# Decoder layers on one core: stack loads issued right behind the stores, quantisation finished on ScalarE, a wait of the output product moved by six matmuls

## The chip, the core and the metric

The kernel runs on one core of a Trainium2 chip. The metric is device time in microseconds (us) for the whole program. Three runs of the kernel before gave a median of 1149.07 us (1145.9 to 1154.97).

## The reference

The input is x, 16 batches of 256 tokens by 256 channels, and a context of the same shape. Three sub-layers follow one another, each ending in a layer norm of the residual sum:

```python
qkv = x @ W_attn + b_attn            # 16 heads of 16 channels, rotary by head index, causal softmax
x   = layernorm(x + softmax(q k^T / 4, causal) v @ W_proj + b_proj)
q, k, v = x @ Wq + bq, ctx @ Wk + bk, ctx @ Wv + bv      # 16 heads of 64 channels
x   = layernorm(x + softmax(q k^T / 8 + alibi, causal) v @ Wo + bo)
x_scale = max(max|x|, 1e-6) / 127    # per token
x_q = clip(round(x / x_scale), -128, 127).astype(int8)
x   = layernorm(x + (x_q @ weight_q^T) * x_scale * weight_scale + bias)
```

## The kernel before

The program is written by hand, engine by engine, with semaphores between them; nothing is reordered by a scheduler. Each engine runs the same sequence of **bodies**, i = -1 to 17, and a body has 32 **steps**. Steps 0 to 15 of body i are the 16 heads of the first attention of batch i; steps 16 to 31 are the 16 heads of the second attention of batch i-1. Beside them, at fixed steps, the table UNITS places the projections of other batches, the layer norms and the quantised product of batch i-2.

One head passes like this. TensorE (PE) computes the scores of two heads at every even step, VectorE (DVE) masks them and takes the row maxima, ScalarE (ACT) takes the exponentials and their sums, TensorE transposes them, VectorE copies them out, and TensorE multiplies by the values. TensorE computes the scores of a pair only once the maxima of all heads ahead are taken (`wait(pe, max_ready, n)`), since there are two score banks.

**Stacks.** The first attention runs on q and k split in three bf16 parts. GpSimd and ScalarE produce the parts at steps 12 to 17 of body i for batch i+1. SyncE's queue (SP) stores them to DRAM, q's and k's, 384 KB each (`store_parts`, L459), and loads them back in stacked order, six DMAs of 128 KB for q_st and six for k_st (`load_stack`, L471). TensorE waits for all twelve at step 0 of the next body.

**Reciprocals.** The sums of the exponentials are inverted and transposed by VectorE (`invert`), for all 16 heads of the first attention at step 16 and for groups of four heads of the second at steps 20, 24, 28 and 0. SP stores the result in four small DMAs (`store_recip`, L438) and, once they have landed, reads it back spread over partitions (`spread_recip`, L450), in eight DMAs for the first attention and two of 128 KB for a group of the second. VectorE then divides the output bank by it (`divide_values`, L889): at step 21 for the first attention, at steps 25, 29, 1 and 5 for the groups that begin at step 16, 20, 24 and 28. They are called groups 16, 20, 24 and 28 here. Each division stands in VectorE's order ahead of the next masks.

**Order on SP.** SP issues its DMAs strictly in the order of its `body`, and a wait in front of one holds all that follow. `store_recip` of a group waits for its transpose, `spread_recip` for its stores to have landed.

**Quantisation** of batch i-2: VectorE multiplies x2 by the inverse scale and adds 12582912 to round (`divide`, step 15), then subtracts and clips below (L845) and clips above with output in bf16 (L847) at step 16. TensorE transposes the result at step 18 (unit xqT, L1060).

**Output product** of batch i-2: `o2_piece` at steps 6 to 9 of TensorE, four pieces of 12 matmuls (four chunks of channels by three products). GpSimd splits each divided group in two halves (L550, L552), and y2_split counts these operations, two for each group; piece 1 needs groups 24 and 28.

## Time and profile before

| | us |
|---|---|
| median of 3 runs | 1149.07 |
| profiled execution, its own time | 1153.01 |
| its span (first to last instruction) | 1150.9 |
| TensorE busy | 1001.0 (87%) |
| VectorE busy | 841.9 (73%) |
| ScalarE busy | 708.0 (62%) |
| GpSimd busy | 366.5 (32%) |

The mean granted clock of TensorE is 0.969 of full speed. The durations below come from the one profiled execution, whose time is 3.9 us above the median. In a row of the timeline the numbers are the start in us from the span's start and the duration; "x6" is the count of instructions merged in that row; a bracket gives the idle time of the engine ahead of it and what ended it.

### The profile page before, as it was taken

How to read it: one execution, taken by the hardware profiler on the slowest of the kernel's cores; microseconds unless marked ns; L12 is line 12 of the kernel's file. 1: busy time of each engine (PE TensorE's matmuls, PEld its weight loads, DVE VectorE, ACT ScalarE, POOL GpSimd, SP SyncE). 2: the span in 40 equal slices, each digit the busy share in tenths (PEclk: the TensorE clock that was granted, in tenths of full speed). 3: DMA queues.
4: the chain of work that ended last, by engine and by line, in shares of the span. 5: the costliest groups of instructions: out<-in, count | busy, mean ns of one | idle time of the engine just before them, and what ended most of it. 6: DMA issues, size and time to landing. Idle time of an engine off the chain costs nothing.

```text
span 1150.9 us, 27514 instructions
## 1 busy us (share of the span) xinstructions
PE 1001.0 (87%) x8728; PEld 833.4 (72%) x8728; DVE 841.9 (73%) x3363; ACT 708.0 (62%) x2608; POOL 366.5 (32%) x407
## 2 busy tenths in 40 slices
PE   3468989898999989899998999899899989989882
PEld 3357677776977778787877778687777878777752
DVE  3835767777687777878787787778678787878583
ACT  3637657675666766576675767576576657666350
POOL 2030314333242433324242433324143332322321
PEclk9789999999999999999999999999999999999996
DMA  8643441606144350715244170714416071431010
GB/s 265 97 73 49 79 80 54 115 8 115 47 80 89 65 104 11 118 42 105 63 75 93 39 130 8 115 47 76 93 45 124 10 117 34 92 58 30 28 39 18
DMA packets 121455, 84.27 MB, mean 73 GB/s; under 512 B 17632, under 2 KB 109920, under 8 KB 121312
## 3 DMA queue, kind: packets, MB, share of 16 engines
q1 hardware_dynamic: 120880, 82.51, 36.2%
q8 instruction: 71, 1.16, 0.5%
q14 instruction: 72, 0.59, 0.2%
q10 hardware_dynamic: 432, 0.01, 0.0%
HBM read 65.17 MB, written 17.30 MB: 72 GB/s over the span
## 4 chain that ended last, share of the span: by engine, by line
PE 55%; DMA 16%; DVE 10%; SPq 9%; issue 5%; POOL 3%; ACT 2%; DVEq 0%; POOLq 0%; ACTq 0%
PE proj_bank L991 15%; PE probsT_bank L1116 9%; PE out_bank L1148 7%; DMA recip_dram<-recip_t 7%; PE proj_bank L999 7%; PE proj_bank L1079 6%; DMA k_st<-parts_dram 6%; PE score_bank L1105 5%; SPq L471 4%; DVE masked L856 3%; PE score_bank L1098 3%; DMA recip<-recip_dram 3%; SPq L438 2%; DVE probsT L895 2%; SPq L450 2%
## 5 line engine op out<-in xcount | busy, mean ns | idle before, releaser
L703 ACT ACTIVATE probs<-masked,neg_max 128x128 f32<-128x128 f32 (+1 forms) x1024 | 457.4, 450 | 298.0 <-DVE neg_max L856 295.0
L895 DVE COPY probsT<-probsT_bank 128x384 f32<-128x384 f32 x512 | 260.2, 548 | 66.0 <-PE probsT_bank L1116 65.0
L1116 PE MATMUL probsT_bank<-ident,probs 128*128 128x128 f32 x1536 | 221.4, 280 | 5.4 <-ACT probs L703 3.8
L856 DVE CUSTOM_DVE_ANT_0 masked<-score_bank,mask 128x128 f32<-128x128 f32 (+1 forms) x512 | 152.1, 353 | 85.6 <-PE score_bank L1098 81.9
L1116 PEld LDWEIGHTS probsT_bank<-ident,probs 128*128 128x128 f32 x1536 | 174.9, 143 | 30.8 <-issue 15.4
L703 ACT ACTIVATION_READ_ACCUMULATOR probs<-masked,neg_max 128x1 f32 x1024 | 196.8, 192 | 0.0
L856 DVE CUSTOM_DVE_ANT_0 masked<-score_bank,rel_mask 128x128 f32<-128x128 f32 (+1 forms) x512 | 152.2, 351 | 42.1 <-PE score_bank L1105 39.4
L1148 PE MATMUL out_bank<-probsT,v 128*32 128x256 f32 (+3 forms) x2048 | 146.5, 333 | 23.0 <-DVE probsT L895 23.0
L1148 PEld LDWEIGHTS out_bank<-probsT,v 128*32 128x32 f32 (+1 forms) x2048 | 92.4, 124 | 80.9 <-DVE probsT L895 31.7
L1105 PE MATMUL score_bank<-k,q 64*128 64x128 f32 (+1 forms) x1024 | 118.5, 350 | 2.2 <-DVE neg_max L856 2.0
L550 POOL CAST y2T_h<-recip 128x512 fp32r<-128x512 f32 x64 | 39.9, 624 | 247.7 <-DVE recip L889 247.7
L1098 PE MATMUL score_bank<-k_st,q_st 96*128 96x128 bf16 (+1 forms) x512 | 66.8, 255 | 51.4 <-DMA k_st<-parts_dram 47.2
L526 POOL TENSOR_SCALAR ln_v<-ln_mv 128x2 f32<-128x2 f32 x48 | 10.5, 219 | 275.3 <-DVE ln_mv L786 275.3
L1079 PE MATMUL proj_bank<-wo_h,y2T_h 128*128 128x256 f32 x256 | 77.6, 303 | 23.6 <-POOL y2T_l L552 23.6
L1105 PEld LDWEIGHTS score_bank<-k,q 64*128 64x128 f32 x1024 | 67.0, 186 | 28.8 <-issue 19.2
L856 DVE DVE_READ_ACCUMULATOR2_ANT neg_max<- 128x1 f32 x1024 | 84.1, 82 | 0.2
L552 POOL TENSOR_TENSOR y2T_l<-recip,y2T_h 128x512 fp32r<-128x512 f32 x64 | 81.7, 1277 | 5.1
L1098 PEld LDWEIGHTS score_bank<-k_st,q_st 96*128 96x128 bf16 x512 | 37.8, 100 | 62.5 <-issue 50.4
L991 PE MATMUL proj_bank<-x1T_h,wq_h 128*128 128x256 f32 x256 | 80.9, 316 | 1.7 <-ACT q L692 0.9
L991 PE MATMUL proj_bank<-cT_h,wk_h 128*128 128x256 f32 x256 | 77.1, 301 | 1.0 <-ACT q L692 0.9
L692 ACT ACTIVATE q<-proj_bank,bq_c 128x256 f32<-128x256 f32 x128 | 53.4, 469 | 39.2 <-PE proj_bank L991 39.1
L991 PE MATMUL proj_bank<-x1T_l,wq_h 128*128 128x256 f32 x256 | 75.2, 294 | 0.0
(118 smaller groups left out, 2201.2 us busy)
## 6 DMA issues: line engine op xcount, KB each, us to landing
recip<-recip_dram SPq DMA_DIRECT2D x128, 128.0 KB, 3.1
parts_dram<-parts SPq DMA_DIRECT2D x32, 384.0 KB, 3.7
q_st<-parts_dram SPq DMA_DIRECT2D x96, 128.0 KB, 5.0
k_st<-parts_dram SPq DMA_DIRECT2D x96, 128.0 KB, 5.1
xT_raw<-in_xT SPq DMA_DIRECT2D x16, 256.0 KB, 3.1
x_in<-in_x SPq DMA_DIRECT2D x16, 256.0 KB, 2.8
cT_raw<-in_cT SPq DMA_DIRECT2D x16, 256.0 KB, 4.4
recip<-recip_dram SPq DMA_DIRECT2D x128, 32.0 KB, 1.9
```

The lines of the kernel that those rows point to most:

```text
L552: nc.gpsimd.tensor_tensor(y2T_hl[1][:, p:p + 2], y, y2T_hl[0][:, p:p + 2].bitcast(f32), ALU.subtract).then_inc(y2_split, 1)
L692: done = nc.scalar.activation(dst[:, p], pb[:, n * T:(n + 1) * T], ACT.Identity, bias=bias[:, p:p + 1])
L703: done = nc.scalar.activation(probs[:, t % HEAD_SLOTS, lo:hi], masked[:, t % 2, lo:hi], ACT.Exp, bias=neg_max[:, t % 2, q:q + 1], scale=-1 ...
L856: done = nc.vector.tensor_tensor_reduce(out=masked[:, t % 2, lo:hi], in0=score_bank[t % 2][:, lo:hi], in1=(mask1 if kind == 1 else rel_mas ...
L895: nc.vector.tensor_copy(probsT[:, copy_slot(t)], probsT_bank[t % 2][:, 0:SC]).then_inc(turned_copied, 1)
L991: done = nc.tensor.matmul(pb[:, n * T:(n + 1) * T], w_hl[w][:, k, col:col + P], src_hl[s][:, k], start=(m == 0), stop=(m == len(steps) - 1))
L999: done = nc.tensor.matmul(out_ap, src_hl[s][:, k, q * P:(q + 1) * P], w_hl[w][:, k, lo:hi], start=(m == 0), stop=(m == len(steps) - 1))
L1079: done = nc.tensor.matmul(proj_bank[bank_n][:, q * C:(q + 1) * C], y2T_hl[s][:, k, q * P:(q + 1) * P], wo_hl[w][:, k], start=(half == 0 an ...
L1098: done = nc.tensor.matmul(score_bank[e][:, lo:hi], q_st[:, h + e, q * P:(q + 1) * P], k_st[:, h + e, 0:hi - lo], start=True, stop=True)
L1105: done = nc.tensor.matmul(score_bank[e][:, lo:hi], q2[r:r + D2, h // 2, q * P:(q + 1) * P], k2[r:r + D2, h // 2, 0:hi - lo], start=True, s ...
L1116: done = nc.tensor.transpose(probsT_bank[t % 2][:, c * P:(c + 1) * P], probs[:, t % HEAD_SLOTS, c * P:(c + 1) * P], ident[:])
L1148: done = nc.tensor.matmul(ob[r:r + m, col + lo:col + T], v, probsT[:, copy_slot(t + g - h), plo:phi], start=opens and kt == 0, stop=closes ...
```

## The change

It has three parts. SP loads q_st right behind the stores of the parts, ahead of the store and spread of group 16, and k_st behind that spread, ahead of the store and spread of group 20. VectorE's quantisation becomes a multiply with a clip above (step 15) and a clip below with the rounding constant added (L845's place, step 16); the last operation, the subtraction of the constant with output in bf16, moves to ScalarE, behind the exponentials of step 17. TensorE's piece 1 of the output product waits for three groups at its start and for the fourth after six of its twelve matmuls.

```diff
@@ -492,14 +493,14 @@
                 if there(i + 1):
                     store_parts(i, 0)
                     store_parts(i, 1)
+                if there(i + 1):
+                    load_stack(i, 0)
                 store_recip(i, 16)
                 spread_recip(i, 16)
                 if there(i + 1):
-                    load_stack(i, 0)
+                    load_stack(i, 1)
                 store_recip(i, 20)
                 spread_recip(i, 20)
-                if there(i + 1):
-                    load_stack(i, 1)
                 if there(i - 2):
...
@@ -693,6 +695,11 @@
+            def take_integers(b):
+
+                act.wait_ge(xq_steps, 4 * b + 3)
+                nc.scalar.activation(xq[:], x_div[:], ACT.Identity, bias=minus_round[:, 0:1]).then_inc(xq_steps, 1)
+
             def body(i):
                 for t in range(STEPS):
                     if head := head_of(i, t):
@@ -704,6 +711,8 @@
                         done.then_inc(probs_ready, 1)
+                    if t == 17 and there(i - 2):
+                        take_integers(i - 2)
                     for what in units_at(i, t):
                         unit(i, what)
@@ -836,15 +845,13 @@
                 for q in range(QT):
-                    nc.vector.tensor_scalar(x_div[:, q], x2[:, q], x_inv[:, q:q + 1], ROUND, ALU.mult, ALU.add
+                    nc.vector.tensor_scalar(x_div[:, q], x2[:, q], x_inv[:, q:q + 1], 127.0, ALU.mult, ALU.min
                                             ).then_inc(xq_steps, 1)
 
             def quantise(b):
 
                 dve.wait_ge(xq_steps, 4 * b + 2)
-                nc.vector.tensor_scalar(x_div[:], x_div[:], ROUND, -128.0, ALU.subtract, ALU.max).then_inc(xq_steps, 1)
-                dve.wait_ge(xq_steps, 4 * b + 3)
-                nc.vector.tensor_scalar(xq[:], x_div[:], 127.0, None, ALU.min).then_inc(xq_steps, 1)
+                nc.vector.tensor_scalar(x_div[:], x_div[:], -128.0, ROUND, ALU.max, ALU.add).then_inc(xq_steps, 1)
@@ -1073,9 +1080,11 @@
                 if m == 1:
-                    pe.wait_ge(y2_split, 8 * (i - 2) + 8)
+                    pe.wait_ge(y2_split, 8 * (i - 2) + 6)
                 steps = [(k, w, s) for k in range(half * chunks, (half + 1) * chunks) for w, s in PRODUCTS]
                 for n, (k, w, s) in enumerate(steps):
+                    if m == 1 and n == len(steps) // 2:
+                        pe.wait_ge(y2_split, 8 * (i - 2) + 8)
                     done = nc.tensor.matmul(proj_bank[bank_n][:, q * C:(q + 1) * C],
```

The first place where rows move is SP's queue from the stores of the parts to the last stack load of a body. Before, with the DMA's destination and source, its partitions by elements, and the semaphores it waits for:

```order
L459 DMA parts_dram<-parts 128x6x256 [waits stacks_loaded,parts_ready] x2
L438 DMA recip_dram<-recip_t 8x32 [waits recip_turned]
L438 DMA recip_dram<-recip_t 8x32 x3
L450 DMA recip<-recip_dram 64x512 [waits y2_split,recip_stored1]
L450 DMA recip<-recip_dram 64x512
L471 DMA q_st<-parts_dram 16x16x256 [waits scores_ready,parts_stored_q]
L471 DMA q_st<-parts_dram 16x16x256 x5
L438 DMA recip_dram<-recip_t 8x32 [waits recip_turned]
L438 DMA recip_dram<-recip_t 8x32 x3
L450 DMA recip<-recip_dram 64x512 [waits y2_split,recip_stored1]
L450 DMA recip<-recip_dram 64x512
L471 DMA k_st<-parts_dram 16x16x256 [waits scores_ready,parts_stored_k]
```

The same place in the changed kernel:

```order
L460 DMA parts_dram<-parts 128x6x256 [waits stacks_loaded,parts_ready] x2
L472 DMA q_st<-parts_dram 16x16x256 [waits scores_ready,parts_stored_q]
L472 DMA q_st<-parts_dram 16x16x256 x5
L439 DMA recip_dram<-recip_t 8x32 [waits recip_turned]
L439 DMA recip_dram<-recip_t 8x32 x3
L451 DMA recip<-recip_dram 64x512 [waits y2_split,recip_stored1]
L451 DMA recip<-recip_dram 64x512
L472 DMA k_st<-parts_dram 16x16x256 [waits scores_ready,parts_stored_k]
L472 DMA k_st<-parts_dram 16x16x256 x5
L439 DMA recip_dram<-recip_t 8x32 [waits recip_turned]
L439 DMA recip_dram<-recip_t 8x32 x3
L451 DMA recip<-recip_dram 64x512 [waits y2_split,recip_stored1]
```

Each stack load has moved ahead of one store and one spread: the reciprocals of group 16 now stand behind q_st, those of group 20 behind k_st. Everything behind the second spread of group 20 (the store of the output, groups 24 and 28) keeps its order.

The second place is ScalarE around the exponentials of steps 16 to 18. Before:

```order
L703 ACTIVATE probs,sums<-masked,neg_max 128x128 [waits turned,max_ready]
L703 ACTIVATE probs,sums<-masked,neg_max 128x256
L703 ACTIVATE probs,sums<-masked,neg_max 128x128 [waits turned,max_ready]
L703 ACTIVATE probs,sums<-masked,neg_max 128x256
L684 COPY xqT<-proj_bank 128x512 [waits proj_full0]
```

The same place in the changed kernel:

```order
L710 ACTIVATE probs,sums<-masked,neg_max 128x128 [waits turned,max_ready]
L710 ACTIVATE probs,sums<-masked,neg_max 128x256
L701 ACTIVATE xq<-y_out,minus_round 128x512 [waits xq_steps]
L710 ACTIVATE probs,sums<-masked,neg_max 128x128 [waits turned,max_ready]
L710 ACTIVATE probs,sums<-masked,neg_max 128x256
L686 COPY xqT<-proj_bank 128x512 [waits proj_full0]
```

One operation is added between the exponentials of steps 17 and 18; the copy of the transposed integers keeps its place.

The third place is VectorE at step 16, behind the masks of the two heads. Before:

```order
L872 RECIPROCAL recip_h<-sums 128x2x4x2 [waits probs_ready]
L879 STREAM_TRANSPOSE recip_t<-recip_h 128x32 [waits recip_h_ready]
L845 TENSOR_SCALAR y_out<-y_out 128x512 [waits xq_steps]
L847 TENSOR_SCALAR xq<-y_out 128x512 [waits xq_steps]
L895 COPY probsT<-probsT_bank 128x384 [waits pv_done,turned] x2
```

The same place in the changed kernel:

```order
L879 RECIPROCAL recip_h<-sums 128x2x4x2 [waits probs_ready]
L886 STREAM_TRANSPOSE recip_t<-recip_h 128x32 [waits recip_h_ready]
L854 TENSOR_SCALAR y_out<-y_out 128x512 [waits xq_steps]
L902 COPY probsT<-probsT_bank 128x384 [waits pv_done,turned] x2
L863 ISA masked,neg_max<-score_bank,rel_mask 128x128 [waits scores_ready,probs_ready]
```

One operation is gone between the transpose of the reciprocals and the two copies.

## Rows read from the trace of the kernel before

**Rows 1.** The waits of PE: consumer, what it waited for, us in total, times, longest.
```profile
PE score_bank L1098 <- DMA k_st<-parts_dram: 47.2, 15, 12.6
PE proj_bank L1079 <- POOL y2T_l L552: 23.6, 16, 5.9
PE out_bank L1148 <- DVE probsT L895: 23.0, 22, 1.5
```

**Rows 2.** Timeline of SP's queue in one body: start, us, line, DMA, count.
```profile
589.88 0.96 SPq L459 DMA_DIRECT2D parts_dram<-parts  x2
...
595.88 2.99 SPq L471 DMA_DIRECT2D q_st<-parts_dram  x6
...
605.23 1.09 SPq L450 DMA_DIRECT2D recip<-recip_dram  x2
606.42 2.98 SPq L471 DMA_DIRECT2D k_st<-parts_dram  x6
```

**Rows 3.** Timeline of PE in the same body and at the next step 0.
```profile
584.87 1.40 PE L1148 MATMUL out_bank<-probsT,v 128*32 128x256 f32 x28 [1.46 <-DVE probsT L895]
...
615.82 0.49 PE L1098 MATMUL score_bank<-k_st,q_st 96*128 96x128 bf16 x4 [2.94 <-DMA k_st<-parts_dram]
```

**Rows 4.** Timeline of DVE there: divisions of groups 16 and 20, then L803.
```profile
601.67 0.68 DVE L889 TENSOR_TENSOR recip<-out_bank,recip 128x512 f32<-128x512 f32 x1
...
609.98 0.68 DVE L889 TENSOR_TENSOR recip<-out_bank,recip 128x512 f32<-128x512 f32 x1
...
611.88 0.68 DVE L803 TENSOR_TENSOR x1T_l<-proj_bank,x1T_h 128x512 fp32r<-128x512 f32 x1
```

**Rows 5.** Timeline of SP's queue, first and last of 14 such stores of parts.
```profile
125.83 0.96 SPq L459 DMA_DIRECT2D parts_dram<-parts  x2
...
986.14 0.96 SPq L459 DMA_DIRECT2D parts_dram<-parts  x2
```

**Rows 6.** Timeline of PE, step 0 behind the first and the last of these.
```profile
152.04 0.80 PE L1098 MATMUL score_bank<-k_st,q_st 96*128 96x128 bf16 x4 [4.70 <-DMA k_st<-parts_dram]
...
1013.19 0.49 PE L1098 MATMUL score_bank<-k_st,q_st 96*128 96x128 bf16 x4 [2.72 <-DMA k_st<-parts_dram]
```

**Rows 7.** Timeline of SP's queue in body 0, a load right behind the stores.
```profile
75.25 0.96 SPq L459 DMA_DIRECT2D parts_dram<-parts  x2
78.08 1.34 SPq L471 DMA_DIRECT2D q_st<-parts_dram  x3
```

**Rows 8.** DMA issues on the page: KB each, median us to landing.
```profile
parts_dram<-parts SPq DMA_DIRECT2D x32, 384.0 KB, 3.7
```

**Rows 9.** Chain of waits: start, us, what; a piece of the product, a store's landing.
```profile
501.45 1.41 PE proj_bank L1079 x12
...
1119.97 1.34 DMA recip_dram<-recip_t
```

**Rows 10.** Timeline of SP's queue, a store right behind q_st.
```profile
795.22 3.35 SPq L471 DMA_DIRECT2D q_st<-parts_dram  x6
798.61 1.35 SPq L438 DMA_DIRECT2D recip_dram<-recip_t  x4
804.36 1.09 SPq L450 DMA_DIRECT2D recip<-recip_dram  x2
```

**Rows 11.** Timeline of SP's queue, a store right behind k_st.
```profile
872.16 2.98 SPq L471 DMA_DIRECT2D k_st<-parts_dram  x6
...
881.15 1.09 SPq L450 DMA_DIRECT2D recip<-recip_dram  x2
```

**Rows 12.** Timeline of DVE, a division that waited for the spread of rows 11.
```profile
884.61 0.69 DVE L889 TENSOR_TENSOR recip<-out_bank,recip 128x512 f32<-128x512 f32 x1 [1.24 <-DMA recip<-recip_dram]
```

**Rows 13.** Groups by line: busy us, mean ns, idle before.
```profile
L847 DVE TENSOR_SCALAR xq<-y_out 128x512 bf16<-128x512 f32 x16 | 20.1, 1256 | 0.6
...
L714 ACT CAST parts<-qk 128x512 bf16<-128x512 f32 x32 | 20.8, 649 | 4.5 <-POOL qk L559 4.5
```

**Rows 14.** Windows: PE busy and granted clock, DMA share, GB/s.
```profile
616.00:620.00 4.00, 4.00 (x24) 0.57 0.22 66
```

2 lines of the change are left out of this document (added).

## The prediction

> **What bounds the kernel now.** I read the page's busy shares first: TensorE 87%, VectorE 73%, so TensorE's own work or what interrupts it sets the time. Next its waits [rows 1]. Three kinds stand out: step 0 of a body waits for the stacks (47.2 us in 15, of which 12.6 us are the start-up; 34.6 us in the 14 bodies that follow), piece 1 of the output product waits for GpSimd's last split (23.6 us in 16), and the values' product waits for VectorE's copies (23.0 us in 22, about 1.4 us in each body behind the quantisation).
>
> Then the timeline of one body on SP, TensorE and VectorE [rows 2 to 4]. I count from P, the start of the stores of the parts, here 589.88. SP reaches P when it has issued the eight spreads of the first attention. They follow VectorE's transpose at step 16, which stands ahead of the quantisation in VectorE's order, so no part of the change moves P within its body. In this body q_st is loaded at P+6.0 and k_st at P+16.5, and TensorE starts step 0 at P+25.9 after 2.94 us of idle. VectorE divides group 16 at P+11.8 and group 20 at P+20.1, without waiting at either. Over the 14 bodies that have both reciprocals and stacks (P from 125.83 to 986.14, step 0 from 152.04 to 1013.19 [rows 5, 6]; first and last give 26.2 and 27.1) step 0 comes at P+25.8 on average, and the last spread before k_st, not data or compute, decides when k_st starts.
>
> **The stack loads.** Each load moves ahead of one store and one spread; six DMAs of 128 KB each are issued either way. The question is what the reciprocals pay, since they now stand behind the stacks.
>
> 1. q_st waits for q's parts to be stored. In body 0 the load already stands right behind the stores and starts 2.83 us after P [rows 7]; the median landing of all these stores is 3.7 us [rows 8]. I take 2.8 (the same order of DMAs as in the change) and keep 3.7 as the upper bound. So q_st starts at P+2.8 rather than P+6.0.
> 2. Group 16's store now follows q_st directly. A small store with nothing ahead lands 1.34 us after its issue [rows 9], but not here: in [rows 10] four stores were issued right behind q_st, and the spread that waits for them started 9.1 us after q_st's first DMA; in [rows 2] it was 9.35 us. In all 14 bodies it is 8.4 to 10.1 us, 9.3 on average, whether the store was issued at once or 1 to 2 us later. So the landing follows the drain of the stack ahead. Spread 16 starts at P+2.8+9.3 = P+12.1.
> 3. k_st follows that spread's issue (605.23 to 606.42: 1.2 us [rows 2]): P+13.3, 3.8 us earlier than the 14 bodies' average of P+17.1. The stack would be there at about P+22.2.
> 4. Group 20's store now stands behind k_st. A store behind k_st landed 9.0 us after k_st's first DMA in [rows 11]. I take 9.3 as for q_st: spread 20 at P+22.6.
> 5. From a spread's issue to the division that waited for it: 3.46 us [rows 11, 12]. Group 16 can be divided at P+15.6, against P+12.2 on average now; group 20 at P+26.1, against about P+20.5. **Both divisions become waits of VectorE**, and the masks of the next heads stand behind them.
> 6. VectorE needs 1.90 us from the start of the division of group 20 through the masks of steps 30 and 31 (609.98 to 611.88 [rows 4]), and TensorE may not start step 0 before these maxima. Step 0: P+26.1+1.9 = P+28.0.
>
> So step 0 moves from P+25.8 to P+28.0: **2.2 us later in each of 14 bodies, +31 us**, although the stacks themselves arrive 3.6 us earlier. What is late next: the reciprocals of group 20 where it was k_st. Groups 24 and 28 and the store of the output keep their order behind this, and by then no stack is in flight; I cost them at nothing. If their cover were gone, each would cost its excess over one step of some 2 us.
>
> **The quantisation.** VectorE loses L847, 1.26 us a body [rows 13]; its other two operations keep their sizes. ScalarE gains one of the same size, 0.65 us by the nearest cast of 512 columns from f32 to bf16 [rows 13], between two exponentials, beside VectorE's copies; it fits since TensorE transposes the integers a step later. The copies come 1.3 us earlier and most of TensorE's 1.4 us wait goes [rows 3]. But 13 of these waits lie in the bodies 2 to 14, in the stretch that steps 1 to 6 above bound from outside, and P does not move: TensorE would only arrive earlier at VectorE's new waits. Counted at nothing there. Its cover is that wait; without it the part is worth up to 1.4 us a body, 18 us. Body 15, without stacks, and the serial tail get about 0.6 us each: -1 us.
>
> **The output product.** Six matmuls of piece 1 run ahead of the last split: half of 1.41 us [rows 9], 0.7 us, less than the wait it eats (1.0 us or more in nearly all 16). From there to P TensorE has work without a stop except the wait behind the quantisation, so it carries through: 16 x 0.7 = **-11 us**. Bounds 0 and -11.
>
> **Clock.** After 7 of the 14 stalls at step 0 the granted clock stood at half (1.2 GHz) for some time; in [rows 14] it was 0.57 over 4 us, 1.7 us of work. All of these followed waits of 2.5 us or longer, and others as long were followed by none. The new waits are smaller pieces (about 2 us at step 28, 1 at step 30, 2 at step 0), with more idle in all. I take no change; bounds -12 us (all gone) and +12 us (in every body).
>
> **The sum.** +31 -11 -1 = +19 us. The profiled execution would go from 1153.0 to 1172; against the median of the runs, 1149.07, it gives **1168 us**. A measurement of this kernel can tell about 1% from no change.
>
> **Rivals.**
>
> *The small stores are not held up* (faster). Then group 16's store, issued at P+5.8 to P+7.1, lands 1.34 us later, k_st starts near P+10 and is there at P+19, group 20 can be divided about P+19 where it is wanted about then, and TensorE bounds the stretch by itself: step 0 at P+25.8 less 2.5 us (its average wait for k_st) less 1.4 us (behind the quantisation). That is -3.9 x 14 = -55, with the product -11, the clock -12 and the tail -1: 1070 us. Against it stand all 14 landings of step 2; for it, that in none of them the stack had been issued right behind the stores of the parts. The Trainium skill (DMA: Bandwidth & Descriptors, Anatomy of one DMA) has a fixed cost of about 2 us and a term by bytes, and by that alone a store of a few KB would be there in 2 us and this case would hold. The same page (Queues, rings and completion order) says that a semaphore's increment lands only behind every earlier write of its DMA engine, which speaks for the forecast. Chance 0.10.
>
> *Late, but by less.* The point from which it decides is step 0 at P+25.8. If the two landings take 8.4 us each, the shortest of the 14, and the rest stands, step 0 comes at P+26.2: +6 -11 -1 = -6, 1143 us, within 1%. Between that and P+27.4 lie 1143 to 1160 us. Chance 0.22. If the drain is shorter still (the store behind q_st no longer meets the traffic of the spread issued just ahead of it) and the clock's loss goes, 1100 to 1137 us; chance 0.10.
>
> *Later still.* q's parts take the median 3.7 us (+0.9 x 14 = +13) or the clock falls in every body (+12): 1180 to 1193 us. This goes with the forecast's mechanism. Chance 0.13.
>
> *The change does not move the loads* can be excluded by the order of the rows; the gain in k_st's start is bounded by step 1 to 3.
>
> **Chances.** The forecast itself 0.45 (1160 to 1180). Slower by over 1% (above 1160.6): 0.45+0.13 = 0.58. Within 1%: 0.22. Faster (below 1137.6): 0.20. The range of 1130 to 1190 leaves out the fast rival, most of the case between 1100 and 1137, and the end of the slow one, together about 0.2.
>
> **What would show it.** In the trace after, VectorE's division L889 of groups 16 and 20 waits for the spread, 3 to 5 us each, in 14 bodies, and these waits head VectorE's list (step 5). SP's gap from q_st's first DMA to spread 16 is 9 us, and the same from k_st to spread 20 (2, 4). TensorE's wait for k_st is nearly gone, and its waits for VectorE's maxima at steps 28 and 0 have come in its place (6). The wait at the values' product behind the quantisation is gone, that for the last split is some 0.7 us shorter. The forecast is wrong if group 20's reciprocals arrive before P+24, or if the interval from step 0 to P changes by more than 1 us.

## The result and the profile after

The changed kernel takes **1197.5 us** (median of 4 runs, 1187.64 to 1200.11) against 1149.4 us before, a ratio of **1.040 [1.033, 1.047]**: 48 us slower. The forecast was 1168 us with a range of 1130 to 1190, so the sign was right and the time was outside the range. The profiled execution took 1200.11 us with a span of 1198.3, against 1153.0 and 1150.9 before.

The page of the kernel after, parts 1 and 4 (busy time of each engine; shares of the chain that ended last):

```profile
PE 1032.1 (86%) x8728; PEld 851.8 (71%) x8728; DVE 835.5 (70%) x3347; ACT 716.1 (60%) x2624; POOL 364.0 (30%) x408
...
PE 33%; DMA 26%; SPq 19%; DVE 11%; issue 5%; POOL 3%; ACT 2%; DVEq 0%; POOLq 0%
```

Before, the chain was TensorE to 55%, DMA to 16% and SP's queue to 9%. Now DMA and SP's queue together have 45%: the body has become a chain of transfers. TensorE's busy time grew by 31 us with the same 8728 matmuls, and its mean granted clock fell from 0.969 to 0.955. VectorE gave up 16 operations that took 20.1 us [rows 13], but its busy time fell by only 6.4 us (841.9 before).

Waits of the kernel after (consumer, what it waited for, us in total, times, longest):

```profile
DVE recip L896 <- DMA recip<-recip_dram: 114.4, 37, 6.7
...
PE score_bank L1114 <- DVE neg_max L863: 39.2, 24, 4.2
PE score_bank L1107 <- DVE neg_max L863: 22.6, 15, 2.8
PE out_bank L1157 <- DVE probsT L902: 20.4, 30, 1.0
...
PE proj_bank L1088 <- POOL y2T_l L554: 15.1, 17, 4.9
PE score_bank L1107 <- DMA k_st<-parts_dram: 13.9, 1, 13.9
```

The last line answers to the first of [rows 1]: of TensorE's waits for k_st only the start-up's is left. In their place stand waits for VectorE's maxima, 61.8 us in 39, and these in turn hang on the first line: VectorE waits for the spread reciprocals 114.4 us in 37, where before it was 23.7 us in 18. The wait for the last split fell from 23.6 to 15.1 us. The wait for VectorE's copies, which was to go, is still there: 20.4 us in 30 against 23.0 in 22.

SP's queue in the body whose P is 612.59, and VectorE's divisions of groups 16 and 20 and TensorE's step 0 there (they answer to [rows 2 to 4]):

```profile
612.59 0.96 SPq L460 DMA_DIRECT2D parts_dram<-parts  x2
615.42 2.83 SPq L472 DMA_DIRECT2D q_st<-parts_dram  x6
618.28 1.35 SPq L439 DMA_DIRECT2D recip_dram<-recip_t  x4
624.89 1.09 SPq L451 DMA_DIRECT2D recip<-recip_dram  x2
626.08 4.42 SPq L472 DMA_DIRECT2D k_st<-parts_dram  x6
630.55 1.36 SPq L439 DMA_DIRECT2D recip_dram<-recip_t  x4
635.85 1.09 SPq L451 DMA_DIRECT2D recip<-recip_dram  x2
```

```profile
629.26 0.69 DVE L896 TENSOR_TENSOR recip<-out_bank,recip 128x512 f32<-128x512 f32 x1 [4.57 <-DMA recip<-recip_dram]
...
639.41 0.69 DVE L896 TENSOR_TENSOR recip<-out_bank,recip 128x512 f32<-128x512 f32 x1 [2.14 <-DMA recip<-recip_dram]
```

```profile
641.26 0.51 PE L1107 MATMUL score_bank<-k_st,q_st 96*128 96x128 bf16 x4 [1.61 <-DVE neg_max L863]
```

q_st starts at P+2.83 and k_st at P+13.5. Group 16 is divided at P+16.7 after a wait of 4.57 us, group 20 at P+26.8 after 2.14, and TensorE starts step 0 at P+28.7. That is the forecast's chain, member for member. The means over the 14 bodies, in us from P:

| | before | forecast | after | after, constant last |
|---|---|---|---|---|
| q_st starts | 6.67 | 2.8 | 3.01 | 2.98 |
| spread 16 | 5.44 | 12.1 | 12.51 | 12.04 |
| k_st starts | 17.12 | 13.3 | 13.70 | 13.36 |
| division of group 16 | 12.11 | 15.6 | 16.99 | 16.31 |
| spread 20 | 15.93 | 22.6 | 23.43 | 22.47 |
| division of group 20 | 20.62 | 26.1 | 27.23 | 26.15 |
| step 0 | 25.80 | 28.0 | 29.15 | 28.00 |
| from step 0 to the next P | 40.47 | 39.8 | 40.24 | 39.65 |

The last column is an experiment below that differs from the changed kernel in one thing, where a constant of 4 bytes a partition lies. It agrees with the forecast within 0.1 us at step 0, so the 1.15 us by which step 0 came too late hang on that constant; in the time it is about half of the miss of 29.5 us (below).

The spans can be added up: to the first P +3.2 us (125.83 to 129.05), from P to step 0 3.35 x 14 = +47, from step 0 to P -0.23 x 13 = -3, the rest nearly nothing; together +47.4. Forecast were +31 and -9 for the two middle ones and -1 for the tail.

### The profile page after: what moved, and what is told of

Read it like the earlier page. It is cut to its first block, busy times and chain, and to the rows that moved or that the text cites. A ratio compares the mean times of both kernels' runs of the same rounds, so it can differ in the third digit from the quotient of the medians.

```text
span 1198.3 us, 27515 instructions
## 1 busy us (share of the span) xinstructions
PE 1032.1 (86%) x8728; PEld 851.8 (71%) x8728; DVE 835.5 (70%) x3347; ACT 716.1 (60%) x2624; POOL 364.0 (30%) x408
## 4 chain that ended last, share of the span: by engine, by line
PE 33%; DMA 26%; SPq 19%; DVE 11%; issue 5%; POOL 3%; ACT 2%; DVEq 0%; POOLq 0%
DMA recip_dram<-recip_t 14%; PE proj_bank L998 13%; DMA recip<-recip_dram 7%; SPq L472 7%; SPq L451 6%; PE proj_bank L1088 5%; PE probsT_bank L1125 5%; DVE masked L863 5%; SPq L439 4%; DMA parts_dram<-parts 3%; PE out_bank L1157 3%; PE score_bank L1107 2%; DVE probsT L902 2%; POOL y2T_l L554 2%; PE score_bank L1114 2%
## 5 line engine op out<-in xcount | busy, mean ns | idle before, releaser
L1125 PE MATMUL probsT_bank<-ident,probs 128*128 128x128 f32 x1536 | 226.9, 284 | 5.3 <-ACT probs L710 3.3
L1125 PEld LDWEIGHTS probsT_bank<-ident,probs 128*128 128x128 f32 x1536 | 178.3, 145 | 34.8 <-issue 21.1
L1157 PE MATMUL out_bank<-probsT,v 128*32 128x256 f32 (+3 forms) x2048 | 146.6, 333 | 20.5 <-DVE probsT L902 20.4
L1114 PE MATMUL score_bank<-k,q 64*128 64x128 f32 (+1 forms) x1024 | 122.2, 358 | 39.4 <-DVE neg_max L863 39.2
L896 DVE TENSOR_TENSOR recip<-out_bank,recip 128x512 f32<-128x512 f32 x64 | 44.0, 687 | 114.5 <-DMA recip<-recip_dram 114.4
L1107 PE MATMUL score_bank<-k_st,q_st 96*128 96x128 bf16 (+1 forms) x512 | 66.4, 254 | 36.7 <-DVE neg_max L863 22.6
L1088 PE MATMUL proj_bank<-wo_h,y2T_h 128*128 128x256 f32 x256 | 79.1, 309 | 15.1 <-POOL y2T_l L554 15.1
L998 PE MATMUL proj_bank<-x1T_h,wq_l 128*128 128x256 f32 x256 | 75.0, 293 | 0.0
```

The costliest lines, as they stand in the source:

```text
L998: done = nc.tensor.matmul(pb[:, n * T:(n + 1) * T], w_hl[w][:, k, col:col + P], src_hl[s][:, k], start=(m == 0), stop=(m == len(steps) - 1))
L1088: done = nc.tensor.matmul(proj_bank[bank_n][:, q * C:(q + 1) * C], y2T_hl[s][:, k, q * P:(q + 1) * P], wo_hl[w][:, k], start=(half == 0 an ...
L1107: done = nc.tensor.matmul(score_bank[e][:, lo:hi], q_st[:, h + e, q * P:(q + 1) * P], k_st[:, h + e, 0:hi - lo], start=True, stop=True)
L1114: done = nc.tensor.matmul(score_bank[e][:, lo:hi], q2[r:r + D2, h // 2, q * P:(q + 1) * P], k2[r:r + D2, h // 2, 0:hi - lo], start=True, s ...
L1125: done = nc.tensor.transpose(probsT_bank[t % 2][:, c * P:(c + 1) * P], probs[:, t % HEAD_SLOTS, c * P:(c + 1) * P], ident[:])
L1157: done = nc.tensor.matmul(ob[r:r + m, col + lo:col + T], v, probsT[:, copy_slot(t + g - h), plo:phi], start=opens and kt == 0, stop=closes ...
```

## The experiments

### The three parts alone

**e1_old_order** is the changed kernel with SP's old order:

```diff
                     store_parts(i, 1)
-                if there(i + 1):
-                    load_stack(i, 0)
                 store_recip(i, 16)
                 spread_recip(i, 16)
                 if there(i + 1):
-                    load_stack(i, 1)
+                    load_stack(i, 0)
                 store_recip(i, 20)
                 spread_recip(i, 20)
+                if there(i + 1):
+                    load_stack(i, 1)
```

> The changed kernel with SP's old order (q_st behind the spread of group 16, k_st behind that of group 20); quantisation and output product as changed. Theory A, the order alone makes it slow: the median of before (1149) less 0.7 us x 16 for the output product and 1 us for the tail, so 1135 to 1142 us, step 0 still waiting for k_st at P+25.8. Rival B, the operation added on ScalarE or the split wait carries a part of the slowdown: 1152 us or more. Rival C, the quantisation's 1.4 us a body is worth something too once the order is old: 1120 to 1130 us.

Measured: 1158.21 us, 1.012 [1.007, 1.016], in rival B's range. Two parts that were to save 12 us cost 11 by the medians and 13 by the ratio. One of them costs something that the sum does not have.

**e2_only_order** is the kernel before with SP's new order alone.

> The kernel before with SP's new order alone. Theory A: slower than the changed kernel by the 0.7 us x 16 that the output product is missing, or as slow as it where that gain is swallowed by a half clock: 1195 to 1210 us; VectorE waits at the divisions of groups 16 and 20, 5 and 2 us in each of 14 bodies. Rival B (ScalarE or the split wait carries a part): 1165 to 1185 us.

Measured: 1192.15 us, 1.041 [1.037, 1.045], just under theory A's range and far above rival B's. Step 0 stands at P+28.12 and the interval from it to P at 40.50, both as forecast for this part. The profiled span grew by 36.8 us (1187.7), of which 2.32 x 14 = 32.5 lie between P and step 0; the medians differ by 45 (1147.14 us for the kernel before, run beside it).

**e3_only_o2** is the kernel before with the output product's wait split (6 at the start of piece 1, 8 at its seventh matmul).

> The kernel before with the wait of the output product split alone. As predicted 16 x 0.7 us less: 1138 us. Rival D, the gain does not reach P, the start of the stores of the parts, because the wait returns elsewhere between steps 7 and 16 or because the clock falls at other places: 1146 to 1151 us.

Measured: 1135.33 us, 0.990 [0.987, 0.994], 11.8 us faster. The row of this kernel's waits for the last split:

```profile
PE proj_bank L1081 <- POOL y2T_l L552: 10.9, 16, 3.7
```

It was 23.6 us in 16 [rows 1], so 0.79 us less each time, and 16 x 0.7 had been forecast.

**e4_only_quant** is the kernel before with the quantisation's part alone: ScalarE's last step, VectorE's two operations, and the constant `minus_round`, placed where the change has it.

> The kernel before with the quantisation finished by ScalarE alone. Forecast's reading: TensorE's 1.4 us wait behind the quantisation goes, and step 0 then waits 1.4 us longer for k_st, so 1147 to 1150 us. Rival C: it is worth up to 1.4 us in each of 13 bodies, 1131 us. A longer wait at step 0 may also bring more half-clock stretches: then up to 1160 us.

Measured: 1167.35 us, 1.017 [1.012, 1.022]. This was costed at -1 us and costs +20, more than any of the three ranges allowed. Groups by line (busy us, mean ns), of this kernel:

```profile
L854 DVE TENSOR_SCALAR y_out<-y_out 128x512 f32<-128x512 f32 x16 | 20.5, 1283 | 0.0
...
L701 ACT ACTIVATE xq<-y_out,minus_round 128x512 bf16<-128x512 f32 x16 | 11.4, 710 | 22.6 <-DVE y_out L854 22.6
```

ScalarE's new operation takes 0.71 us (0.65 forecast). But VectorE's remaining operation, 0.43 us long before, now takes 1.28. Of the 1.26 us that VectorE was to be rid of, 0.40 are left: 0.43 + 1.26 - 1.28. And q_st and k_st land later: 5.2 and 5.5 us on the page instead of 5.0 and 5.1. Neither is anything that the new instructions do by themselves.

### The constant

`minus_round` stands ahead of all large tiles and takes 32 bytes of each partition, so every tile behind it moves: parts from 104128 to 104160, q_st from 110272 to 110304, k_st from 118464 to 118496. Before, these addresses were multiples of 64.

**e8_const_last** is e4_only_quant with the constant behind all tiles, so that they stand where they stood:

```diff
-        minus_round = sb("minus_round", [P, 1])
         minus_half = sb("minus_half", [P, QT])
...
+        minus_round = sb("minus_round", [P, 1])
         def scratch(of, lo, size, k):
```

> The quantisation alone, as in the run before (1167 us), but the new constant (128 x 1) is allocated behind all other tiles. In the change it stands ahead of x_in and moves every tile behind it by 32 bytes: q_st from address 110272 (a multiple of 64) to 110304 (32 beyond one), k_st and the parts likewise. Theory E, the address makes the stack loads slow: 1145 to 1150 us, and the time from k_st's first DMA to step 0 falls back from 9.1 to 8.7 us. Rival F, ScalarE's added operation or GpSimd's hold on VectorE's one makes it slow: stays at 1160 to 1170 us.

**e9_before_shift** is the kernel before with an unused constant of the same size in that place, and nothing else:

```diff
+        shift = sb("shift", [P, 1])
         minus_half = sb("minus_half", [P, QT])
```

> The kernel before with an unused tile of 128 x 1 in the place of the constant, so that all tiles behind it move by 32 bytes and nothing else changes. Theory E: 1160 to 1170 us, all of the slowdown of the quantisation. Rival F: 1147 us, as before.

Measured: e8_const_last 1158.86 us, 1.011 [1.006, 1.017], between the two theories' ranges; e9_before_shift 1177.45 us, 1.029 [1.024, 1.034], above theory E's. **An unused 128x1 tile makes the kernel 2.9% slower.** Two things come with it.

The first is the transfers. DMA issues on the page (KB each, median us to landing) of e8_const_last, then of e9_before_shift:

```profile
q_st<-parts_dram SPq DMA_DIRECT2D x96, 128.0 KB, 4.9
k_st<-parts_dram SPq DMA_DIRECT2D x96, 128.0 KB, 5.0
```

```profile
q_st<-parts_dram SPq DMA_DIRECT2D x96, 128.0 KB, 5.2
k_st<-parts_dram SPq DMA_DIRECT2D x96, 128.0 KB, 5.4
```

The packets of these loads are 512 bytes, and in the trace a packet of that size (two thirds of them belong to these loads, one third to the stores of the parts) took, on average: in SP's old order 53.8 to 54.7 ns at the old addresses (before, e3, e8, e11) and 56.9 to 57.7 at the new ones (e1, e4, e9); in the new order 54.7 to 55.2 (e2, e12b, e16) and 58.8 (after, e13). That is 6 to 7% more between the means. Only this one shift was run, so which multiple matters, 64 bytes or another, is not shown. Where the stacks overlap more, as in e5, e14 and e15 below, it is 57.8 to 58.5 at the old addresses too, so the figure compares kernels of one order only. The Trainium skill (DMA: Bandwidth & Descriptors, How a descriptor splits into AXI transactions) says that a descriptor that does not start on a multiple of 256 bytes is read with extra beats. By that rule I estimate 23 beats of 32 bytes instead of 22 for 512 bytes at these addresses, 4.5% more, of reading. Here the loads' packets took longer, and it is their destination that moved; the stores of the parts, which read from moved addresses, landed in a median of 3.5 to 3.7 us at the new addresses and 3.4 to 3.7 at the old ones. So no row here bears out the rule for reading, and what slows the loads stays open.

The second is the order in which two engines reach for SBUF. At step 16 VectorE's operation L845 (L854 after) and GpSimd's addition to x (L580, L582) start within 0.1 us of each other. Timelines, GpSimd and VectorE: before, then e4_only_quant, then e9_before_shift.

```profile
519.10 1.45 POOL L580 TENSOR_TENSOR x<-x,bf_b 128x512 f32<-128x512 f32 x1
...
518.99 0.42 DVE L845 TENSOR_SCALAR y_out<-y_out 128x512 f32<-128x512 f32 x1
519.45 1.37 DVE L847 TENSOR_SCALAR xq<-y_out 128x512 bf16<-128x512 f32 x1
```

```profile
527.24 1.27 POOL L582 TENSOR_TENSOR x<-x,bf_b 128x512 f32<-128x512 f32 x1
...
527.31 1.48 DVE L854 TENSOR_SCALAR y_out<-y_out 128x512 f32<-128x512 f32 x1
```

```profile
528.00 1.49 DVE L846 TENSOR_SCALAR y_out<-y_out 128x512 f32<-128x512 f32 x1
529.52 1.26 DVE L848 TENSOR_SCALAR xq<-y_out 128x512 bf16<-128x512 f32 x1
```

Where VectorE starts 0.11 us ahead it is done in 0.42 us. Where GpSimd starts 0.07 us ahead, the same operation ends only 0.28 us behind GpSimd's. The 1.26 us mean of L847 [rows 13], which I took for its size, was such a hold too. The Trainium skill (SBUF — State Buffer, Who interferes with whom) says that when VectorE works in one of its two-port modes, whoever issues first has the shared port pair for the whole instruction; the rows agree, 0.42 against 1.48 us. In e9_before_shift both operations are held, in e8_const_last none (425 ns mean). Why 32 bytes move the two starts I did not find out.

The tile moves the starts, but it does not settle the race. In most bodies of before, e8_const_last and e16_const_last_again (below) VectorE starts 0.10 to 0.15 us ahead; with the tile in front GpSimd is ahead, by 0.06 to 0.07 us in most bodies of the changed kernel, e1, e4 and e9, and VectorE is held. In e13_changed_again (below), which is the changed kernel run once more, GpSimd is ahead by only 0.03 to 0.04 us, and VectorE's operation is held in one body of 16 (mean 460 ns, against 1284 in the changed kernel's first trace). One body of it, GpSimd and VectorE:

```profile
542.33 1.55 POOL L582 TENSOR_TENSOR x<-x,bf_b 128x512 f32<-128x512 f32 x1
...
542.37 0.38 DVE L854 TENSOR_SCALAR y_out<-y_out 128x512 f32<-128x512 f32 x1
```

The two cost different things. In e9_before_shift step 0 comes 2.0 us later than before (P+27.81 for P+25.80), and 1.65 us of that are there when k_st's first DMA is issued (P+18.77 for P+17.12), so they come from the chain ahead of the load, in which VectorE's two held operations stand; only 0.36 us lie between that DMA and step 0. Against e8_const_last, e4_only_quant is 0.48 us later at k_st's first DMA and 0.56 us from there to step 0.

### The clock behind a longer wait

e8_const_last frees VectorE of 1.26 us a body and moves no large tile, and yet is 1.1% slower than before: its TensorE waits for k_st 61.1 us, before it was 47.2 [rows 1]. **e11_old_order_mended** is e1_old_order with the constant last, and GpSimd's addition waits for VectorE's operation (so the race is always won):

```diff
-                    pool.wait_ge(xq_steps, 4 * b + 2)
+                    pool.wait_ge(xq_steps, 4 * b + 3)
```

> Old order on SP, output product as changed, quantisation as changed with the constant last and with GpSimd's add of bf_b to x2 held until VectorE's operation of step 16 is done (it waits for 4b+3 instead of 4b+2), so that VectorE's operation takes 0.43 us and not 1.49. Theory E with the forecast's reading that step 0 waits for k_st anyway: as the output product alone, 1133 to 1138 us. Rival C, the freed 1.1 us a body is worth something: 1120 to 1130 us. Rival F: 1150 us or more.

Measured: 1143.83 us, 1.002 [0.998, 1.005], in none of the three ranges. It has e3_only_o2's gain, a VectorE that is less busy (825.2 us against 840.5) and no shift, and should not be slower than e3_only_o2's 1135.33 (0.990). Page, part 1 of e3_only_o2 and of e11_old_order_mended:

```profile
PE 998.1 (88%) x8728; PEld 831.4 (73%) x8728; DVE 840.5 (74%) x3363; ACT 707.9 (62%) x2608; POOL 377.4 (33%) x407
```

```profile
PE 1016.3 (89%) x8728; PEld 849.6 (74%) x8728; DVE 825.2 (72%) x3347; ACT 715.1 (62%) x2624; POOL 362.3 (32%) x408
```

TensorE is busy 18 us longer at the same work, with a mean clock of 0.954 against 0.972. The place is step 0. In the old order the stacks' arrival is fixed from outside, so an earlier TensorE only waits longer for k_st (mean 3.41 us in e11_old_order_mended, 2.18 in e3_only_o2). Step 0 of a body in each, first the timeline, then the window behind it (busy time and instructions of TensorE, its weight loads, VectorE, ScalarE and GpSimd, then TensorE's granted clock, DMA share, GB/s), e3_only_o2 ahead of e11_old_order_mended:

```profile
611.59 0.49 PE L1100 MATMUL score_bank<-k_st,q_st 96*128 96x128 bf16 x4 [2.12 <-DMA k_st<-parts_dram]
...
612.00:616.00 4.00, 4.00 (x37) 3.79 (x37) 2.55 (x12) 2.98 (x12) 0.00 (x0) 1.00 0.19 67
```

```profile
615.45 0.49 PE L1107 MATMUL score_bank<-k_st,q_st 96*128 96x128 bf16 x4 [2.62 <-DMA k_st<-parts_dram]
...
616.00:620.00 4.00, 4.00 (x23) 4.00 (x22) 2.59 (x13) 2.69 (x10) 0.00 (x0) 0.57 0.21 67
```

In the same 4 us TensorE runs 37 matmuls at full clock (2.4 GHz) and 23 where the granted clock stood at half (1.2 GHz) for most of the window. I counted all 98 such stalls of the seven kernels with the old order:

| TensorE's wait at step 0 | stalls | clock fell to half |
|---|---|---|
| under 1.5 us | 11 | 0 |
| 1.5 to 2.5 | 26 | 9 |
| 2.5 to 3 | 17 | 9 |
| 3 to 3.5 | 15 | 13 |
| over 3.5 | 29 | 29 |

With a fall the interval from step 0 to P is 0.2 to 1.7 us longer, by kernel (e3_only_o2 40.26 against 39.10, e11_old_order_mended 40.49 against 39.76 in the one body without a fall that has the interval), and e11_old_order_mended had 12 falls in 14 bodies to e3_only_o2's 5. At 1.2 us each the 7 more falls are some 8 us of the 11 by which the spans of the two differ (1145.9 and 1135.3). So time saved ahead of a wait that is fixed from outside was not merely worth nothing, as the prediction had it; most of the loss goes with the half clock. The rest is not told apart: the quantisation's part also adds ScalarE's operation, and e11_old_order_mended holds GpSimd's addition back, and neither was run by itself. In the ten traces whose stack loads stand earlier, a fall at step 0 came more often behind a wait of 1.5 to 2.5 us (25 of 36), and behind 3 of 92 under 1.5.

### The changed kernel with the constant last

**e12_order_const_last**, **e12b_const_last** (one run) and **e16_const_last_again** are the same kernel, the changed one with `minus_round` behind all tiles. **e13_changed_again** is the changed kernel, run beside e16 on the same chip. The profiled execution of e12 took 5407 us, the other three 1178 to 1183; its trace isn't read.

> The changed kernel with the constant allocated last and nothing else. Theory E: the order alone (1192 us) less the output product (12 us), so 1178 to 1184 us; the time from k_st's first DMA to the spread of group 20 falls from 9.7 to about 9.1 us, and step 0 comes at P+28.0. Rival F: 1195 to 1200 us.

> The changed kernel with the constant allocated last once more, for its trace. From k_st's first DMA to the spread of group 20 9.1 us (9.7 in the changed kernel), step 0 at P+28.0 to 28.3, packets of 512 B about 50 ns (55 in the changed kernel).

> The changed kernel itself once more, beside the next one. 1190 to 1198 us.

> The changed kernel with the constant allocated last, on the same chip. If the address costs what the traces show (step 0 at P+29.2 against P+28.0, and 0.6 us more from step 0 to P, in 14 bodies): 20 to 25 us less than the changed kernel. If the earlier ratios hold: 9 us less.

| run | median us | ratio to before |
|---|---|---|
| e12_order_const_last | 1181.85 | 1.032 [1.026, 1.037] |
| e12b_const_last | 1174.07 | one run |
| e13_changed_again | 1193.45 | 1.041 [1.036, 1.047] |
| e16_const_last_again | 1178.7 | 1.028 [1.023, 1.033] |

On the same chip the constant's place is worth 14.8 us between the medians, between the two values that had been expected (20 to 25 and 9). The two profiles e13/e16 show where: step 0 at P+29.08 and P+28.11, the interval behind it 40.46 and 39.62 (together some 24 us, since e13's profiled execution, 1205.08 us, is the slowest of its five). Packets of 512 B took 58.8 and 54.7 ns, not the 55 and 50 of the expectation. VectorE's operation is held in neither, so between these two it is the transfers and the clock, and not the port. Nor does the wait at the values' product tell them apart. Row of e13_changed_again's waits:

```profile
PE out_bank L1157 <- DVE probsT L902: 6.1, 12, 1.1
```

It is 5.3 us in 12 in e16_const_last_again and 5.4 in 13 in e12b_const_last, and 20.4 in 30 in the changed kernel's first trace. The wait that the prediction wanted gone goes once VectorE wins the port, wherever the tiles stand. It is not seen in the time: the changed kernel is 4.0% slower than before in its first set of runs, where VectorE was held in the trace, and 4.1% in e13_changed_again, where it was not.

### What delays the small stores

The prediction took 9.3 us from a stack's first DMA to the spread whose store stood behind it, as the drain of the stack. **e6_half_stacks** is the kernel with the constant last that leaves out half of each stack load (three of six DMAs) in all bodies but the first:

```diff
-                for s in range(SLOTS):
+                for s in range(SLOTS if not there(i) else SLOTS // 2):
```

> The changed kernel with the constant last and only three of the six loads of each stack from body 0 on (the other half of the stacks keeps the values of the first batch, so the output is not the reference's). Theory of the drain: the time from a stack's first DMA to the spread behind it falls from 9.1 us by about half of the stack's 7 us of traffic, to 5 to 6 us; divisions of group 16 wait 1 to 2 us, of group 20 hardly, and the time falls by 30 us or more, below 1150 us. Rival: a store behind any stack load takes a fixed 9 us and only the issue of three DMAs (1.3 us) is saved: 7.5 us or more.

Measured: 1094.09 us in one run. From q_st's first DMA to spread 16 now 5.8 us where it was 9.1, from k_st to spread 20 6.3, and the division of group 16 waits 2.0 us. SP's queue in one body:

```profile
565.40 1.34 SPq L472 DMA_DIRECT2D q_st<-parts_dram  x3
...
571.09 1.09 SPq L451 DMA_DIRECT2D recip<-recip_dram  x2
```

The store lands with the stack's size: a drain, not a fixed price.

**e7_only_q_early** (constant last) moves only q_st; both groups' stores and spreads stand ahead of k_st.

> The changed kernel with the constant last and only q_st moved ahead; k_st stands behind the spread of group 20, as before the change. By the forecast's steps: spread 16 at P+12.1, division 16 at P+15.6 (3.5 us late), the stores of group 20 follow at P+13.3 with no stack in flight and land 2.3 us later, spread 20 at P+15.6, k_st at P+16.8, step 0 at P+25.5, as in the old order: 1135 to 1148 us. So of the two moves that of k_st, with group 20 behind it, costs the time. Rival: each late division costs its own: 1160 us.

Measured: 1147.44 us, 1.003 [1.000, 1.005], in the forecast's range, with step 0 at P+26.54 (25.5 expected). Its nearest neighbour with the old order is e11_old_order_mended (1.002). Moving q_st alone is neither gain nor loss; what costs is k_st ahead of group 20.

**e5_act_stores** (constant last, GpSimd's wait as in e11_old_order_mended) keeps the new order of the loads but lets ScalarE issue the stores of groups 16 and 20, at its steps 21 and 25, on its own DMA queue:

```diff
-                store_recip(i, 16)
                 spread_recip(i, 16)
...
-                store_recip(i, 20)
                 spread_recip(i, 20)
...
+                    if t in {21: 16, 25: 20}:
+                        store_recip(i, {21: 16, 25: 20}[t])      # act.dma_start
```

> The changed kernel with the constant allocated last, GpSimd's add held behind VectorE's quantisation, and the four small stores of groups 16 and 20 issued by ScalarE's own DMA queue at steps 21 and 25, ahead of the time at which SP reaches their place. Theory H, the stores are late only because they stand behind the stack in SP's queue: they land about 2 us after ScalarE issues them, spread 16 goes out right behind q_st at about P+6 and spread 20 soon after its stores, step 0 comes before P+25: 1090 to 1130 us. Rival I, a store's completion comes only after the stack's writes on the same DMA engines whatever queue it is on: spread 16 still at P+12, spread 20 still 9 us behind k_st, 1180 us.

Measured: **1124.85 us, 0.983 [0.980, 0.987], the fastest of the kernels that compute the reference's output**, 21 us under the kernel before run beside it (1145.88). One body on SP's queue, ScalarE's queue in it, and a piece of the chain of waits (start, us, what):

```profile
575.61 0.97 SPq L467 DMA_DIRECT2D parts_dram<-parts  x2
578.46 2.82 SPq L479 DMA_DIRECT2D q_st<-parts_dram  x6
581.38 1.09 SPq L458 DMA_DIRECT2D recip<-recip_dram  x2
582.56 2.99 SPq L479 DMA_DIRECT2D k_st<-parts_dram  x6
594.79 1.09 SPq L458 DMA_DIRECT2D recip<-recip_dram  x2
```

```profile
575.89 0.62 ACTq L711 DMA_DIRECT2D recip_dram<-recip_t  x2
...
585.60 0.34 ACTq L711 DMA_DIRECT2D recip_dram<-recip_t  x1
```

```profile
585.60 9.17 DMA recip_dram<-recip_t
```

Group 16's store leaves from P+0.3 to P+1.8, ahead of q_st, and is there by P+5.8, so k_st starts at P+7.0 here (mean 7.86) instead of P+13.4: for this store theory H holds. Group 20's store leaves by P+10 on the other queue and lands 9.17 us later all the same, as rival I had it. But both stacks now drain back to back, and spread 20 goes at P+18.5 (mean) instead of P+22.5.

The packets show what is late. A row of the DMA queues has the queue, its packets, MB and share of 16 engines; q10 is ScalarE's queue, q1 is SP's. In the window 586:590 q1 has 984 packets and q10 has none. In 590:594:

```profile
q10 hardware_dynamic: 64, 0.00, 2.8%
```

So the store issued by 585.60 had not moved a byte 4.4 us later. These are 32 packets of data and 32 of increments. The data ran from 590.61 to 593.5, the last 7.9 us behind its last issue, while the last DMA of k_st landed at 594.74. Over the 14 bodies the last data packet comes 6.0 us behind the last issue, and the spread 2.1 us behind that; a store with nothing ahead [rows 9] has its last data packet 0.8 us behind the issue and lands 0.5 us later. Most of the delay is thus that the store's own data waits behind the stacks, on either queue. The second rule that the prediction had put beside the fast rival is the Trainium skill's strongly ordered increment (DMA: Bandwidth & Descriptors, Queues, rings and completion order): a semaphore's increment lands behind every earlier write of its DMA engine, across queues. The 9.17 us are in line with it, but by the packets it can account only for a part of the last 1.3 us. The fixed cost of about 2 us of that page's section Anatomy of one DMA, given there for DMAs of GpSimd's path, does not describe these stores when they meet a stack.

**e14_store16_first** asks whether the second queue matters or only the place of group 16's store: everything on SP, in the order parts, store 16, q_st, spread 16, k_st, store 20, spread 20. **e15_store16_old_quant** has this order and the split wait of the product, with the quantisation of before.

> Everything on SP's queue: stores of the parts, store of group 16's reciprocals, q_st, spread 16, k_st, store and spread of group 20; constant last, GpSimd's add held, output product as changed. Theory J, group 16's store only has to be issued before q_st, whatever the queue, and group 20's completion waits for the stack on either: as with ScalarE's queue, 1118 to 1128 us, spread 16 at about P+6.5, k_st at P+8, spread 20 at P+18.5. Rival K, ScalarE's queue itself was what helped: 1150 us or more.

> The same order on SP and the output product as changed, but the quantisation of the kernel before (two operations of VectorE, GpSimd's add in its old place, no constant). If VectorE's 1.4 us a body is worth its time once k_st is early: 14 to 20 us slower than the run before this one, 1135 to 1145 us. If VectorE's waits for the reciprocals of groups 16 and 20 cover it: within 5 us of it.

Measured: 1153.41 us, 1.007 [1.004, 1.010], and 1157.17 us, 1.009 [1.006, 1.012]. The expectation that the place alone would do it (theory J) failed, and rival K's range holds the time. SP's queue in e14_store16_first:

```profile
590.50 2.57 SPq L439 DMA_DIRECT2D recip_dram<-recip_t  x4
593.18 2.77 SPq L472 DMA_DIRECT2D q_st<-parts_dram  x6
596.04 1.09 SPq L451 DMA_DIRECT2D recip<-recip_dram  x2
597.23 2.98 SPq L472 DMA_DIRECT2D k_st<-parts_dram  x6
600.26 1.36 SPq L439 DMA_DIRECT2D recip_dram<-recip_t  x4
610.00 1.09 SPq L451 DMA_DIRECT2D recip<-recip_dram  x2
```

Means over the bodies, against e5_act_stores: q_st starts at P+3.85 instead of P+3.02, since the four stores occupy SP's queue for 2.57 us; from there to spread 20 it is 16.68 us instead of 15.45. Together 2.06 us at spread 20, 1.6 at step 0, 22 us in 14 bodies, and the spans differ by 23.3 (1144.8 and 1121.5; the medians differ by 28.6, since e14's profiled execution is its fastest). The store of group 20 is no quicker beside k_st than behind it: from its last issue to spread 20 it takes 8.1 us in e5_act_stores and 7.9 here. The second queue helps because the store is issued sooner, at P+10.4 on average against P+12.6, where SP first has to issue the four stores of group 16 ahead of q_st and all of k_st. The quantisation's part, between e15 and e14, is worth 3.8 us between the medians, which is just clear of the spread of the runs.

## Why the prediction missed

**The stack loads, steps 1 to 6: right.** Without the shift each came within 0.7 us of the forecast, step 0 within 0.1 (P+28.00 and 28.11 for 28.0). Step 5, spread to division, was too short: 3.7 us at group 20 and, with k_st issued right behind the spread, 4.3 at group 16, for 3.46; the drain of steps 2 and 4 was 9.1 where I took 9.3, and the two nearly cancel. The chain in VectorE and TensorE was as written: the reciprocals of group 20 took k_st's place. Of the marks set out for it, VectorE's waits at both divisions (5.0 us at group 16, and 2.2 at group 20, where 3 to 5 had been named for each), the 9 us gap and the vanished k_st wait showed.

**The output product: right.** -11.8 us alone (-11).

**The quantisation: the step that failed.** "Counted at nothing" with "-1 us" for the tail; alone, in the old order, it cost +20 us. Three things were missing, and the first is what cost time in the changed kernel. (a) The added tile was costed as its one memset. Its 32 bytes moved parts, q_st and k_st, and the sum had no term for a moved tile; in the changed kernel, on one chip, that term is 14.8 us. (b) "Its other two operations keep their sizes": the 1.26 us of L847 was a hold by GpSimd and not a size, as its twin L845 with 0.43 us for the same elements should have told me, and with the shift the hold could pass to the other operation. (c) "Its cover is that wait" took a longer wait for free. A part that frees TensorE ahead of an outside wait was given the bounds 0 and a gain, where it was a loss: e8_const_last, the quantisation's part with no large tile moved, is 1.1% (13 us) slower than before, with 13 falls of the clock at step 0 for 7. The runs show a cost of (b) and (c) in the old order only. In the new one they leave no mark: e2_only_order less the product's 11.8 us is 1180, and e16_const_last_again, which adds the quantisation to these, takes 1178.7.

**The clock: bounds in place, value wrong.** Zero was taken, with +12 for a fall in every body. In the stretch of the 14 bodies the granted clock stood at half for 61 us of the changed kernel against 27 before, which is some 17 us of work more. Of it 24 us lie around step 0; they hold the interval behind step 0 at 40.24 (41.05 in bodies with such a fall, 39.73 in the others) where 39.8 had been forecast and the constant last gives 39.65. The rest, 38 us, begins between P+18 and P+21, at TensorE's new wait behind the late division of group 16. With the constant last it is 61 us too (e12b_const_last), 58 of them beginning between P+16 and P+20, so there the half clock is as common and step 0 still on time; how much of it reached the end was not told apart.

**The sum against the median: a small error of its own.** I made the sum against the profiled 1153.0 and took 4 us off. That execution is at the slow end of before (the medians of its other sets of runs are 1141 to 1149). I take part of its surplus to lie in stalls that the new chain replaces, which is not shown. The changed body is a chain of transfers with a length of its own, so its time should have been summed by itself: the 1172 us before that step stand nearer than 1168 to what the kernel with the constant last takes (1174.1, 1178.7, 1181.9).

**The ledger.** Measured +48, and +46 where the changed kernel ran again (e13_changed_again). The 46 are the forecast's +19, the constant's place 15 (e13 against e16, clock included), and 12 more that e16_const_last_again is slower than before beyond the 19 (1178.7 - 1147.6 = 31). By the profiled executions it is slower by only 23.6 us (1176.6 and 1153.0), 4.6 beyond the 19. The other 7.5 are what lies between profile and median on the two sides: before's profiled execution is 5.4 us above its median in that set, e16's 2.1 below. e2_only_order shows the same, 45 us by medians and 36.8 by its profile, so this surplus belongs to the moved loads and not to the quantisation. Why the medians lie further apart than the two traces stays open.

**The rivals.** *Not held up* fell: spread 16 came at P+12.5, and e6_half_stacks and the 9.17 us row exclude a fixed landing. *Late by less* fell too: the drain was 9.1 on average and not 8.4. *Later still* named 1180 to 1193 us, with the right mechanism; of its two causes q's parts did not land late (q_st at P+3.01, not 3.7), and the clock fell more often but around step 0 in 6 bodies of 14, as against 7 before. No rival had an added tile in it.

## What to carry to other kernels

Count what an edit allocates, not only what it issues: a tile ahead of others moves their addresses, and the test is one run with the tile and nothing else. When two operations of one size have different means in the profile, the longer one may be waiting inside itself; look at what another engine runs at that moment before counting it as a gain. Where a wait is fixed from outside, shorten the chain behind it (here the small store that stood behind a stack, issued earlier and on another queue) rather than the work in front of it, which here only lengthened the wait.

## What the runs showed of the hardware

- **Address**: loads of 512-byte packets into tiles that were moved by 32 bytes, from a multiple of 64 to 32 beyond one, took 6 to 7% longer a packet (58.8 ns against 54.9 in one order), and 128 KB landed in a median of 5.2 to 5.5 us instead of 4.9 to 5.1 (one exception each way: q_st 5.0 in e1_old_order, k_st 5.2 in e3_only_o2). In the changed kernel the move is worth 14.8 us (e13_changed_again against e16_const_last_again). With the race for the port it is 2.9% of the kernel in the old order (e9_before_shift).
- **Port**: a start 0.07 us behind GpSimd's turned a 0.42 us operation of VectorE into 1.48 us; in e13_changed_again a start 0.032 to 0.036 us behind by the trace did not (0.38 us), and then GpSimd's own took 1.55 us instead of 1.27.
- **Clock**: at step 0 in the kernels with the old order the granted clock fell to half after none of 11 waits of TensorE under 1.5 us and after 42 of 44 over 3 us. The quantisation's part, which saves VectorE 1.3 us a body, came out as 8.5 us more in the end (e11_old_order_mended against e3_only_o2, by medians on two chips; 1.1% by the ratios to before).
- **Completion**: a store of a few KB on ScalarE's queue landed 9.17 us after its issue while SP's queue drained two stacks, although a store with nothing ahead takes 1.34 us [rows 9]. Its data packets themselves ran only 5.0 to 7.9 us behind the issue. On SP's own queue behind the stacks it was no slower (7.9 us from the last issue to the spread on average, against 8.1).
